# Gates of the first output tiles moved beside the last scans, x kept in bf16, early tail loads, and paired-column diagonals in an eight-core state-space layer

**Profile.** One profiled execution on the slowest core, in us unless ns is written; L12 is line 12 of the kernel. 1 busy time (PEld: TensorE's weight loads), 2 busy tenths in 40 slices (PEclk: granted clock), 3 DMA queues, 4 the chain that ended last, 5 costly groups with the idle time before them and its releaser, 6 DMA issues.

```text
span 3159.6 us, 56729 instructions; the slowest of 8 cores (3128.6 to 3159.6 us)
## 1 busy us (share of the span) xinstructions
PE 2513.4 (80%) x16928; PEld 1279.3 (40%) x16928; DVE 2883.4 (91%) x1858; ACT 2241.2 (71%) x2984; POOL 2484.3 (79%) x1203
## 2 busy tenths in 40 slices
PE   4857888887788888877888888777788888679997
PEld 1323444444334444443344444433344444334443
DVE  3888999999999999999999999999899999968855
ACT  3448888787778887877888878778677776535532
POOL 1337999998979999999799999998899999933200
PEclk8977999999779999998699999986899999889999
DMA  8822122123131221231212212313655543175641
GB/s 218 294 65 77 58 61 63 54 63 98 57 84 61 61 63 54 63 98 58 84 61 61 63 51 63 98 57 94 173 134 141 160 114 88 51 253 187 207 147 67
DMA packets 298981, 316.23 MB, mean 100 GB/s; under 512 B 119837, under 2 KB 224317, under 8 KB 298239
## 3 DMA queue, kind: packets, MB, share of 16 engines
q1 hardware_dynamic: 294528, 299.49, 31.7%
q0 software_dynamic: 4160, 13.12, 1.4%
HBM read 217.87 MB, written 94.67 MB: 99 GB/s over the span
## 4 chain that ended last, share of the span: by engine, by line
DVE 32%; issue 26%; PE 23%; ACT 11%; DMA 5%; DVEq 1%; POOL 1%; SPq 1%; ACTq 0%; POOLq 0%
DVE hb L1583 22%; PE psb L1009 5%; ACT da L1344 4%; PE psY L1025 4%; PE psG L970 3%; PE psG L924 3%; PE psP L1088 2%; DMA wstage<-w_in 2%; DVE cacc L1499 1%; PE psG L941 1%; PE psP L1098 1%; PE psG L910 1%; DMA uc<-u_hbm 1%; DVE xlnb L1652 1%; DVE Lt L1655 1%
## 5 line engine op out<-in xcount | busy, mean ns | idle before, releaser
L1814 POOL TENSOR_TENSOR prod<-hb,warena 128x1024 bf16<-128x1024 bf16 x960 | 2069.2, 2185 | 168.1 <-DVE hb L1583 151.9
L1344 ACT ACTIVATE da<-dt,acol 128x1024 f32<-128x1024 f32 x1024 | 1167.8, 1148 | 475.7 <-DVE hb L1583 468.3
L1583 DVE TENSOR_TENSOR_SCAN hb<-da,hstate,psb 128x1024 bf16<-128x1024 f32 x512 | 1155.0, 2322 | 23.3 <-PE psb L1009 15.2
L1583 DVE TENSOR_TENSOR_SCAN hb<-da,psb 128x1024 bf16<-128x1024 f32 x512 | 1128.7, 2265 | 49.2 <-PE psb L1009 40.0
L1009 PE MATMUL psb<-warena,dut 128*128 128x128 bf16 x8192 | 676.5, 230 | 266.9 <-DVE hb L1583 254.5
L1009 PEld LDWEIGHTS psb<-warena,dut 128*128 128x128 bf16 x8192 | 537.6, 103 | 659.7 <-issue 608.8
L1025 PE MATMUL psY<-prod,ident 128*128 128x512 bf16 x2048 | 660.6, 407 | 36.4 <-DVE ybf L1555 31.3
L924 PE MATMUL psG<-xb,wsl 128*128 128x512 bf16 x1536 | 411.4, 392 | 53.3 <-ACT dt L1232 27.6
L924 PEld LDWEIGHTS psG<-xb,wsl 128*128 128x128 bf16 x1536 | 149.3, 100 | 261.1 <-issue 107.2
L941 PE MATMUL psG<-xip,csl 128*128 128x512 bf16 x768 | 205.8, 392 | 32.3 <-ACT dt L1232 16.9
L1841 POOL TENSOR_TENSOR ra<-va,mhalf 128x2 f32<-128x2 f32 x16 | 11.1, 691 | 253.3 <-DVE va L1636 253.3
(11 more groups left out here) (135 smaller groups left out, 2613.3 us busy)
## 6 DMA issues: line engine op xcount, KB each, us to landing
wsl<-w_hbm SPq DMA_DIRECT2D x96, 256.0 KB, 2.8
wsl<-y_hbm SPq DMA_DIRECT2D x96, 256.0 KB, 3.7
wstage<-w_in SPq DMA_DIRECT2D x16, 1024.0 KB, 12.2
usb<-u_hbm SPq DMA_DIRECT2D x64, 256.0 KB, 2.8
zsb<-z_hbm SPq DMA_DIRECT2D x64, 256.0 KB, 3.8
y_hbm<-ybf SPq DMA_DIRECT2D x64, 256.0 KB, 3.1
xf<-x_fm SPq DMA_DIRECT2D x16, 1024.0 KB, 7.2
Lt<-x_tm SPq DMA_DIRECT2D x32, 512.0 KB, 6.9
```

What stands on the lines that cost most here:

```text
L1344: e.activation(out=da[i % NDA][:, :], in_=dt32[g % 2][:, :], func=AF.Exp, scale=acol[:, dc * 16 + n:dc * 16 + n + 1]).then_inc(s_da, 1)
L1583: e.tensor_tensor_scan(hb[Q % 2][:, (n % GN) * SH:(n % GN + 1) * SH], da[i % NDA][:, :], psb[i % 2][:, :], hstate[:, col:col + 1] if sh el ...
L1814: e.tensor_tensor(prod[i % NPR][:, :], hb[(i // GN) % 2][:, n % GN * SH:(n % GN + 1) * SH], warena[:, 16384 + n * SH:16384 + (n + 1) * SH] ...
```

**Old kernel.**

| | us |
|---|---|
| time, median of 3 | 3158.99 (3156.98 to 3166.48) |
| profiled execution: its own time | 3161.14 |
| its span, slowest core (cores from 3128.6) | 3159.6 |
| PE busy (MATMUL) | 2513.4 (80%) |
| VectorE (DVE) busy | 2883.4 (91%) |
| ScalarE (ACT) busy | 2241.2 (71%) |
| GpSimd (POOL) busy | 2484.3 (79%) |
| last scan group's y ready; first mixture of the tail | 2773.3; 2794.4 |

**Reference program.**

```python
xz = x @ in_proj_w; xi, z = jnp.split(xz, 2, axis=-1)
xi = silu(causal_conv4(xi, conv_w) + conv_b)              # width 2048
dt, Bm, Cm = split(xi @ x_proj_w)                          # 64, 16, 16
dt = softplus(dt @ dt_proj_w + dt_proj_b)
h_t = exp(dt_t * A) * h_(t-1) + (dt_t * u_t) * B_t         # 2048 channels x 16 states
y_t = sum_n h_t * C_t + u_t * D
new = (y * silu(z)) @ out_proj_w
fg = sigmoid(x @ fg_w + fg_b)
x1 = layernorm(x + fg * x + (1 - fg) * new)
logits = x1 @ Wg + bg; best_p = max(softmax(logits))
out = layernorm(x1 + (x1 @ We + be) * best_p)
```

**Change tried.**

- The gate matmuls of the first six tiles (`NGT`) are planned as pieces beside the last two groups, with their tanh on ScalarE; the gates of later tiles run six and more tiles ahead of the expert matmuls, on a buffer ring of eight `th` tiles. Three of them are issued before the barrier at the end of the scans.
- x in the layout of the matmuls is written to HBM as bf16 (`x16_hbm`) when it has been cast for the projections, and the tail reads it back instead of reading float32 and casting on ScalarE.
- The tail's first tiles of x, of new features and of x transposed are loaded into rows of SBUF whose scan contents are dead, before the scans end. The barrier waits for the last y to be computed and not for its store; the store is waited for by SyncE alone. GpSimd makes the first two differences before the barrier.
- The float32 pass of the first norm moves from VectorE to ScalarE.
- The diagonals of B: the B columns are stored as bf16, each twice, and the multiply that spreads them runs over pairs of columns.
- The two `dt` matmul groups of a channel group sit one scan apart, and the pieces of projection work are shared out over two or three scans with other counts. GpSimd's `dt` and `du` steps come one product later.

```diff
-    return {0: (12, 14), 15: (1, 3, 5)}.get(blk, (1, 3, 5, 7, 10, 12, 14))
+    return {0: (12, 14), 15: (2, 3, 5)}.get(blk, (2, 3, 5, 7, 10, 12, 14))
+SHARE = {2: (5, 3), 3: (1, 5, 2), 5: (2, 5, 1), 7: (3, 5), 10: (4, 4), 12: (4, 4), 14: (4, 4)}
...
+GSLOTS = [u for u in range((NU - 2) * N + 6, NU * N) if u % N not in (8, 9) or u >= (NU - 1) * N]
...
-        if n == 0 and g + 1 < NU:
-            for hh in range(2):
-                put(("dt", g + 1, hh), [base], [1])
+        if n < 2 and g + 1 < NU:
+            put(("dt", g + 1, n), [base + n], [1])
...
-                put((kind, nxt, j), [base + n, base + n + 1], [4, 4])
+                put((kind, nxt, j), [base + n + k for k in range(len(SHARE[n]))], SHARE[n])
...
+        if base + n in GSLOTS[:4 * NGT:2]:
+            put(("gt",) + divmod(GSLOTS.index(base + n) // 2, 2), [base + n, base + n + 1], (5, 4))
...
-    for k in range(-1, NUNIT + 1):
-        steps += [("T", k - 1, 0), ("T", k - 1, 1), ("N", k + 1, 0), ("G", k + 1, 0), ("M", k - 1, 0),
-                  ("E", k - 1, 0), ("N", k + 1, 1), ("G", k + 1, 1), ("E", k - 1, 1)]
+    steps = [("G", NGT), ("G", NGT + 1), ("G", NGT + 2)]
+    for k in range(1, NUNIT + 1):
+        t = 2 * k - 2
+        steps += [("T", t), ("T", t + 1), ("N", t + 4), ("G", t + NGT + 3), ("M", t), ("E", t),
+                  ("N", t + 5), ("G", t + NGT + 4), ("E", t + 1)]
...
         def after_scan(e):
-            e.wait_ge(s_yst, 16 * NU)
+            e.wait_ge(s_y, NU)
...
+            def store_x16(seg):
+                b, sh = divmod(seg, S // SH)
+                e.wait_ge(s_xc2, 16 * seg)
+                e.dma_start(
+                    out=RawAP(x16_hbm.tensor, x16_hbm.offset + b * D * S + sh * SH,
+                              [[S, 128], [128 * S, 8], [1, SH]]),
+                    in_=ap3(xb, 0, [[8 * SH, 128], [SH, 8], [1, SH]])
+                ).then_inc(s_x16, 16)
...
+            def load_early():
+                e.wait_ge(s_bmm, (NU - 1) * N + 8)
+                for k in range(4):
+                    e.wait_ge(s_nfo[k], 16 * 2 * NT // 4)
+                for j in range(2):
+                    load_tile(j)
+                load_nfy(0)
+                load_xT(3)
+                e.wait_ge(s_prod, (NU - 1) * NP + 8)
+                for j in range(2, 4):
+                    load_tile(j)
+                load_nfy(1)
+                load_xT(4)
...
+            def open_gate(t, h, done, todo):
+                turn, k = TURN["gt", t, h], t // 2
+                if done == 0:
+                    bank(turn)
+                    e.wait_ge(s_xTl[k % NXT], 16)
...
+                for kc in range(done, min(done + todo, NMC)):
+                    e.matmul(psG[turn % 2][:, :],
+                             xT[k % NXT][:, kc * 256 + t % 2 * 128:kc * 256 + t % 2 * 128 + 128],
+                             xb[:, kc * D + h * CS:kc * D + (h + 1) * CS],
+                             start=(kc == 0), stop=False)
+                if done + todo > NMC:
+                    add_bias(psG[turn % 2][:, :], dtx[0], h, CS).then_inc(s_gmm, 1)
...
-                e.activation(out=ap3(bt, 0, [[NTB * N, 128], [N, NTB], [1, N]]),
-                             in_=ap3(src, 0, [[CS, 128], [32, NTB], [1, N]]),
+                e.activation(out=bt[:, :],
+                             in_=ap3(src, 0, [[CS, 128], [1, N], [32, NTB], [0, 2]]),
                                  func=AF.Copy).then_inc(s_gev, 1)
...
+                elif kind == "gt":
...
+                    e.activation(out=th[of][:, half], in_=src[:, :], func=AF.Tanh,
+                                 scale=0.5).then_inc(s_gev, 1)
...
+            def normed(t):
+                k, j = divmod(t, 2)
+                e.wait_ge(s_xlnb, t + 1)
+                e.activation(out=Lt[t % NL][:, :], in_=Lt[t % NL][:, :], func=AF.Identity,
+                             scale=rst1[k][:, j:j + 1], bias=nmr1[k][:, j:j + 1]
+                             ).then_inc(s_ln, 1)
...
                 e.tensor_tensor(
                     ap3(warena, q * GN * NTB * 128,
-                        [[32768, 128], [NTB * 128, GN], [128, NTB], [1, 128]]),
-                    ap3(ident, 0, [[128, 128], [0, GN], [0, NTB], [1, 128]]),
-                    ap3(bt, q * GN, [[NTB * N, 128], [1, GN], [N, NTB], [0, 128]]),
+                        [[32768, 128], [128, GN * NTB], [2, 64], [1, 2]]),
+                    ap3(ident, 0, [[128, 128], [0, GN * NTB], [2, 64], [1, 2]]),
+                    ap3(bt, q * GN * NTB * 2,
+                        [[N * NTB * 2, 128], [2, GN * NTB], [0, 64], [1, 2]]),
                     ALU.mult).then_inc(s_diag, 1)
...
                 e.tensor_scalar(xlnb[j][:, :], L[:, :], rst1[k][:, one], nmr1[k][:, one],
                                 ALU.mult, ALU.add).then_inc(s_xlnb, 1)
-                e.wait_ge(s_xlnb, t + 1)
-                own.mark(e.tensor_scalar(L[:, :], L[:, :], rst1[k][:, one], nmr1[k][:, one],
-                                         ALU.mult, ALU.add))
...
+            e.wait_ge(s_bmm, NU * N)
+            for j in range(2):
+                difference(j)
+            after_scan(e)
```

More of the change, by code:

```diff
@@ L38 @@
 NZ = 4
-PLACES = (7, 14)
+PLACES = (8, 14)
 SKIP = 4
@@ L48 @@
 NL = 10
+NXT = 4
+NTH = 8
+NGT = 6
 def sequence():
@@ L224, in pe_steps @@
 def pe_steps():
-    steps = []
-    for k in range(-1, NUNIT + 1):
-        steps += [("T", k - 1, 0), ("T", k - 1, 1), ("N", k + 1, 0), ("G", k + 1, 0), ("M", k - 1, 0),
-                  ("E", k - 1, 0), ("N", k + 1, 1), ("G", k + 1, 1), ("E", k - 1, 1)]
-    return [(kind, k, j) for kind, k, j in steps
-            if 0 <= k < NUNIT and (kind != "N" or 2 * k + j >= NT)]
+    steps = [("G", NGT), ("G", NGT + 1), ("G", NGT + 2)]
[3 more added lines that the diff above has]
+                  ("N", t + 5), ("G", t + NGT + 4), ("E", t + 1)]
+    return [(kind, t) for kind, t in steps if t < NTILE and (kind != "N" or t >= NT)]
 PE_STEPS = pe_steps()
 RING = {}
-for kind, k, j in PE_STEPS:
+for kind, t in PE_STEPS:
     if kind in "NGE":
-        RING[kind, 2 * k + j] = len(RING)
+        RING[kind, t] = len(RING)
 PAIR = list(RING)
@@ L291, in build_nc @@
         xb = sb("xb", [128, 8 * SH], BF16)
+        dtx = [sb(f"dtx{i}", [DTR + 2, SH], BF16) for i in range(2)]
+        xdbl_b = sb("xdbl_b", [96, SH], BF16)
         ab = ExitStack()
+        low = cursor[0]
         warena = sb("warena", [128, 32768], BF16, ab)
@@ L356, in build_nc, with tile_at @@
         sc_ = ExitStack()
+        cursor[0] = low
+        Lt, dd, nfy, xT, th = [None] * NL, [None] * 4, [None] * 2, [None] * NXT, [None] * NTH
+        def tile_at(group, name, i, width, dt):
+            group[i] = sb(f"{name}{i}", [128, width], dt, sc_)
+        for i in range(2):
+            tile_at(Lt, "Lt", i, D, F32)
+        tile_at(xT, "xT", 3, 8 * 256, BF16)
+        tile_at(nfy, "nfy", 0, 2 * NDC * 128, BF16)
+        for i in range(3):
+            tile_at(dd, "dd", i, D, F32)
+        for i in range(2, 4):
+            tile_at(Lt, "Lt", i, D, F32)
+        tile_at(nfy, "nfy", 1, 2 * NDC * 128, BF16)
+        for i in range(4, NL):
+            tile_at(Lt, "Lt", i, D, F32)
+        tile_at(dd, "dd", 3, D, F32)
+        for i in range(6, NTH):
+            tile_at(th, "th", i, D, BF16)
         web = sb("web", [128, NMC * D], BF16, sc_)
         wob = sb("wob", [128, NDC * D], BF16, sc_)
-        brow = sb("brow", [65, 2 * D], BF16, sc_)
-        onesr = sb("onesr", [65, 128], BF16, sc_)
+        brow = sb("brow", [65, D], BF16, sc_)
         mhalf = sb("mhalf", [128, 2], F32, sc_)
[L362 to L367, removed]
         junk = [sb(f"junk{i}", [128, D], BF16, sc_) for i in range(2)]
@@ L377, in build_nc @@
         smc = sb("smc", [128, 2], F32, sc_)
+        assert cursor[0] <= at_of["ybf"]
+        sb("gap", [128, (at_of["zpre0"] - cursor[0]) // 2], BF16, sc_)
+        for i in range(3):
+            tile_at(xT, "xT", i, 8 * 256, BF16)
+        for i in range(6):
+            tile_at(th, "th", i, D, BF16)
         psP = [ps(f"psP{i}", [128, D], sc_) for i in range(3)]
+        psP = [psP[2], psP[0], psP[1]]
         psT = [ps(f"psT{i}", [128, CS], sc_) for i in range(2)]
@@ L456, in build_nc @@
         s_xtm = [sem(f"s_xtm{i}") for i in range(NL)]
-        s_xfm = [sem(f"s_xfm{i}") for i in range(2)]
+        s_xTl = [sem(f"s_xTl{i}") for i in range(NXT)]
+        s_x16 = sem("s_x16")
         s_nfl = [sem(f"s_nfl{i}") for i in range(2)]
         s_out = [sem(f"s_out{i}") for i in range(NL)]
-        s_xT = sem("s_xT")
         s_pair = sem("s_pair")
@@ L469, in build_nc @@
         s_xlnb = sem("s_xlnb")
+        s_ln = sem("s_ln")
         s_turn = sem("s_turn")
@@ new lines, in load_tile, with load_nfy @@
+            def load_tile(t):
+                b, s0 = divmod(t * 128, S)
+                wait(e, s_out[t % NL], 16 * (t // NL))
+                e.dma_start(out=Lt[t % NL][:, :], in_=x_tm[b, s0:s0 + 128, :]
```

(106 more changed lines are left out.)

136 lines of the change are left out of this document (76 added, 60 removed).

**Predicted.** VectorE was taken to bind the scans and the tail's first twelve pairs, TensorE the last four; 52 us from the tail, 34 from diagonals and 17 from psb waits sum to 103 us: 3056 us, range 3025 to 3095.

**After the run.** Change in run time: -3.1%.

The kernel after takes 0.9692 of the time before (95% interval 0.9667 to 0.9717): 3064.49 us median against 3162.73 us on the same chip, some 97 us less by the ratio. The 3162.73 us count one slow execution of 3214.18 us, which the ratio leaves out; without it the median is 3159.0. The profiled spans fell from 3159.6 to 3062.7 us. One edit of the diff is not in the list of the change: the constant that places ScalarE's SiLU batches (`PLACES`) went from scans 7 and 14 of a group to 8 and 14.

What follows compares the result with a forecast made beforehand.

Steps and rivals of the forecast that it cites:

- Diagonals: In the scans, 16 diagonals at a plain bf16 product's 0.74 ns a column, not 1.25, save 34 us.
- Start of the tail: Between last y and first mixture: with gates, tiles and differences ready, the mixture starts near 2776 us, 18 us earlier.
- Pace of the tail: In tail pairs without output projection: TensorE becomes the limit at about 17.3 us a pair, against some 19.
- the whole tail: Tail: about 296 us of TensorE work from 2786, 15 of stalls, 10 to the end give 3107, 52 us less.
- Waits for psb in the scans: In the scans: half of VectorE's psb waits seem to come from both dt halves before one scan; counted as 17 us.
- Additions that were forecast to hide: In the scans: stores of x and twelve tanh steps hide in slack.

**Why the prediction was right in its sum, and where one term failed.**

**Main cause.** The change took work off the engine that set the pace of each stage, and it closed a gap between them. The scan stage (from the first rebuild of the diagonals of B to the last y) ran 35.5 us shorter, mostly because the 16 VectorE multiplies of these rebuilds took 36.1 us less. The tail ran 61.7 us shorter: 19.9 us between the last y and the first mixture, and 41.6 us in the spacing of the 16 pairs of tiles. There VectorE lost the float32 pass of the first norm, and TensorE, which sets the pace after that, had the gates of six of 32 tiles fewer. Put back one at a time, the late start cost 11.4 us of the tail, the norm pass 15 and the gates of four of the six tiles 18. The sum of both stages is 97 us; the forecast was 103 us and 3056 us, the measured time is 3064.49 us. That the sum came so near is in part luck: the forecast was 16 us too high in the scans and 9 too low in the tail.

**Diagonals: forecast 34 us, right for the multiplies, a little high for the time.** The prediction said that products over pairs would reach the rate of a plain bf16 product. Each multiply fell from 5140 to 2884 ns, 36.1 us for 16. With the old form put back alone, the kernel took 32 us more by the ratio of times and 28.6 by the profiled spans, so VectorE had little slack there. No run shows which edit gave the other 7 of the 35.5 us. The Trainium skill, VectorE: DVE Perf Modes, section "Mode 2×_1P — pack two bf16 into one 32-bit read", says that a two-input operation makes two results in a cycle when all operands are 16-bit with unit step. This trace agrees, since the median multiply of 4096 columns fell from 4604 to 2380 ns once the B operand was bf16 with runs of two; the type and the runs changed together, so no run tells them apart.

**Start of the tail: forecast 18 us earlier, right, but not in the sum.** The first mixture follows the last y after 1.1 us, not 21.0. With the barrier on the store and the loads behind it put back, but the six gates ready, the gap from last scan to first mixture was 17.5 us, against 6.0 after and 24.1 before. So early loads and the looser barrier are 11.4 us of it, shown by a run. The other 6.6 us belong to what that run kept, the ready gates and x in bf16, which were not separated.

**Pace of the tail: mechanism right, size a little low.** The prediction said that TensorE would take over as the limit once VectorE lost a pass, at 17.3 us a pair; it was 16.9, from 18.8. In a window of 150 us the matmuls were busy 150.0 us after and 138.9 before. With the norm pass back on VectorE the pace returned to 18.6 us and the kernel took 15 us more. With two early gates instead of six it took 18 us more, nearly all between the last four pairs, where TensorE alone sets the time.

The forecast of 52 us for the whole tail was 9 us low, and three of its terms missed. It counted TensorE's work from 2786 us, the first gate matmul of the kernel before, 12.8 us after the last y; TensorE in fact began 1.7 us ahead of the last y, which is 14.5 us gained and not counted. Against that, it gave the work as 296 us; TensorE was busy 307.7. The 12 us between are about three tiles of gates (4 us each, by the run with two early gates), which it let overlap the barrier. And it gave 15 us to stalls; TensorE was idle for 8.7.

**Waits for psb in the scans: forecast 17 us, got none.** This is the step that failed. psb is what TensorE makes for each scan. The prediction took half of VectorE's waits for it as caused by the matmuls of both dt halves standing before one scan, and forecast that spreading them would remove 17 us. The waits before scan 2 of a group did fall, from 26.4 to 5.0 us. But those before scans 9 and 10 rose from 11.1 to 38.6, and all waits before scans came to 74.0 us against 72.0 (those for psb alone to 63.7 against 55.2). The prediction gave nothing to another edit of the same diff: twelve SiLU batches of ScalarE, each with two loads of a function table, moved from scan 7 of a group to scan 8. Scan 9 is where TensorE transposes du and needs both psG banks empty; these two PSUM banks are filled by TensorE and emptied by ScalarE. The timeline of one such group in the kernel after shows it:

```profile
1146.14 1.28 ACT L1430 ACT_TABLE_LOAD   x1
...
1149.92 1.28 ACT L1454 ACT_TABLE_LOAD   x1
...
1153.31 0.58 ACT L1416 ACTIVATE zpre<-psG 128x512 f32<-128x512 f32 x1
...
1154.13 0.38 PE L969 MATMUL psG<-ident,du 128*128 128x128 bf16 x4 [0.98 <-ACT zpre L1416]
...
1154.92 0.58 ACT L1358 ACTIVATE xip<-psG 128x512 bf16<-128x512 f32 x1
...
1155.75 0.38 PE L969 MATMUL psG<-ident,du 128*128 128x128 bf16 x4 [1.24 <-ACT xip L1358]
...
1155.97 0.95 PE L1114 MATMUL psb<-warena,dut 128*128 128x128 bf16 x8
...
1157.10 2.35 DVE L1700 TENSOR_TENSOR_SCAN hb<-da,hstate,psb 128x1024 bf16<-128x1024 f32 x1 [1.52 <-PE psb L1114]
```

ScalarE loads a table at 1146.14 for the batch and at 1149.92 another for the exponentials. The bank's emptying to zpre comes at 1153.31 and the other's to xip at 1154.92; TensorE's first transposes wait 0.98 us for the one and the second 1.24 us for the other. Behind them in TensorE's order stands psb at 1155.97, for which VectorE waits 1.52 us. With SiLU left out of the twelve batches (identities in its place, for which no table was loaded), the waits before scans 9 and 10 fell to 12.7 us and the span to 3032.7. In the twelve groups that hold these batches, those waits were 0.0 us before, 23.6 after and 0.0 without the loads. So the better plan of TensorE's pieces removed 21 us of waits, and the table loads just ahead of the transposes took them back. That run removes the loads and does not move them, so it shows what they cost at scan 8, and not what another place would cost. A run that was meant to put the batches back at scan 7 sent six of them to scan 11 instead, and the waits before scan 11 rose from 2.2 to 38.1 us. The Trainium skill, ScalarE: Activation LUTs, section "What ACT_TABLE_LOAD costs", states about 1283 ns for the load and some 1380 ns of drain with it. The load is 1283 ns here too, but it starts 0.02 us after the activation ahead of it, which ends at 1146.12, and the next one starts at 1147.43, right behind it. So the drain is not seen in this trace and the measurement decides: 1.3 us a load.

What is not shown by a run: which of the two edits near scans 0 to 3, the dt halves one scan apart or the first piece at scan 2 instead of 1, emptied the waits before scan 2. Before, 16.5 of those 26.4 us lay in the 15 groups that follow a batch at scan 14, so table loads may have had a part in them too.

**Additions that were forecast to hide.** The gates and tanh steps did: with those of two tiles beside the scans instead of six, the last scan ended at 2733.8 us against 2733.2. The stores of x as bf16 were taken out in no run; that they cost nothing is likely, as the stage is shorter by about what the diagonals save, and not shown.

**What to carry to other kernels.**

When work moves between engines at a stage's limit, work out the pace of the next engine in line first; here 18.8 us a pair became 16.9, the pace of TensorE, which alone was left in the chain of waits. A wait that a new plan removes is counted as gained only when the sum over all places falls. Look at waits by place in the loop, and keep an engine's table switches away from the steps in which another engine needs its buffers emptied. Work taken out of a pipelined tail pays at the end of it, so a part that the stage before can hold is worth its full price, as the four gate tiles were (18 us of time for 15.9 us of matmuls).

**What the runs showed of the hardware that was not expected.**

VectorE's last product of the scans took 2.54 us at 2733.33 (0.69 before), beside GpSimd's first difference, which had started at 2733.20; the median of the 64 such products is 669 ns. The excess, 1.9 us, is about what was left of that difference (the one at 2748.34 takes 2.11 us). With GpSimd's differences put back behind the barrier, the same product is short again:

```profile
2729.77 0.69 DVE L1663 TENSOR_TENSOR prod<-hb,warena 128x1024 bf16<-128x1024 bf16 x1 [0.17 <-DVE hb L1700]
```

From the last scan to the last y it then takes 3.1 us, as before the change, against 4.9 in the kernel after. The Trainium skill, SBUF — State Buffer, section "Who interferes with whom", states that an operation of VectorE with two SBUF inputs contends with one of GpSimd that reads SBUF for a shared pair of ports, which is an exclusive lock; the rows fit that. So part of GpSimd's early start was paid by the last y, about 1.9 us.
